# Routed rows packed without gaps and read at tabled offsets, in the first layer of a two-layer network on one Trainium2 core

## The chip, the cores and the metric

The kernel is one program on one core of a Trainium2 chip. The metric is the device time of an execution in microseconds (us); lower is better. Times inside an execution are counted from the start of its span. The program is written by hand as five streams of instructions, one for each engine: SyncE (SP, which here only issues transfers), GpSimd (POOL), TensorE (PE), ScalarE (ACT) and VectorE (DVE). The streams meet only through semaphores.

## What is computed

The input x is 4 x 1024 tokens of 256 numbers, with a context of 4 x 64. Two layers follow each other; the change lies in the first one alone.

```python
x = x + L0_xattn(ctx, layernorm(x))        # memory compressed by a convolution
x = x + L0_ffn(layernorm(x))               # the change is here
x = x + L1_xattn(layernorm(x), ctx, ctx)   # 16 heads
x = x + L1_ffn(layernorm(x))               # gated experts

def L0_ffn(X):                             # E = 8 experts, K = 2, hidden 128
    shared = silu(X @ sW1 + sb1) @ sW2 + sb2
    activation = sqrt(softplus(X @ routing_W.T + expert_bias))
    top_vals, top_idx = top_k(activation, 2)
    combine[token, e] = top_vals where e was chosen, else 0
    y[e] = silu(X @ rW1[e] + rb1[e]) @ rW2[e] + rb2[e]
    return shared + sum over e of combine[:, e] * y[e]
```

The network needs only two of the eight experts for a token, so the kernel sends each token's row to its two experts and computes nothing else.

## The kernel before

The 4096 tokens are 32 tiles of 128 rows, kept in `X` in on-chip memory; `N0` holds the normalized rows. The first feed-forward network is worked in two groups of 16 tiles (`LG = 2`, `LT = 16`). Each group has 40 **slots** of 128 rows (`LS = 40`); a slot belongs to one expert, and the table `eid` names it.

**Sending.** `scores` computes the router's logits, `choose` (L1635) the two best experts, and `places` (L1599) the place of every row in DRAM, such that each expert begins at a multiple of 128 rows. `choose` ends with the square root of the weights, 13 small operations of DVE from L1658 on, and only then increments `rout` (L1663). On that POOL's `send` (L524 to L529) scatters the rows with indirect transfers, one of 128 rows each, 32 for a group, into `XS`. A row is 260 wide: column 256 holds the weight, so the second expert's rows can go only when the first ones have landed and the column has been overwritten (L541). Since a slot's last rows may be gaps, SP first fills `XS` with zeros (L345, L358).

**Slots.** SP's `routed_rows` (L368) loads slot j's rows into one of `XB = 8` buffers `fx` (L383), always from row 128*j, six slots ahead (`AHEAD`), and stores the results `fy` (`YB = 4` buffers) into `YL` (L391). It is one queue: `load(j + 6)`, then a wait until slot j is done, then its store. PE's `routed` (L840) has for each slot two transposes of `fx` (L849), `up` (four products of 128 columns, L670), and `down`: one product of `fh` with the expert's `rw2` and a second one that adds the expert's bias, a matrix of ones times `b2p` (L867). ACT has the silu (L1214) and the scaled copy into `fy`, by column 256 of `fx` (L1220). DVE reads the expert's number into a register (L1679), copies the expert's weights to a fixed place (`fw`, L1682) and the transposed rows out of PSUM (`fxT`, L1684). Around all of it stands the shared expert, `shared(g)`: `shared_up`, a silu, `shared_down` with the same kind of bias product, and the copy out.

**Collecting.** POOL's `collect` (L545) adds the results back with indirect transfers that read `YL` at the rows' slots and accumulate into `X` (L552), 32 for a group.

The order of PE is written out by hand:

```python
for j in range(3, PAIRS):
    fold(j)                 # products of layer 1's weights, ahead of time
shared(0)
scores(1)
ranks(1)
routed(0)
shared(1)
routed(1)
meet()                      # all engines; layer 1's attention follows
```

`bias_low` (L1548) makes the low part of `b2p`: b2p is the bias split in two for the product's number format. `memory_norm` and `memory_add` (L1556) add the compressed memory to `X` and are DVE's work ahead of `scores`.

Of the kernel before, what the change touches and what calls it, by code (L numbers as in the profile page):

```python
# [36 lines left out]
P = 128  # L37
# [41 lines left out]
XB, YB = 8, 4  # L79
# [8 lines left out]
def build(nc, x, ctx_in, conv_w, conv_b, rout_w, rout_b, sw1, sb1, sw2, sb2, rw1, rb1, rw2, rb2,  # L88
          wq, bq, wk, bk, wv, bv, wo, bo, wr, w1, w2, w3, out):
    st = ExitStack()  # L90
    with st:
# [15 lines left out]
        ones_r = ones[:, :].bitcast(F32R)  # L107
# [21 lines left out]
        hot = hot2[:, 0, :]  # L129
        sp_x, sp_e, sp_r = (sb(n, [P, 2, LT]) for n in ("sp_x", "sp_e", "sp_r"))  # L130
# [11 lines left out]
        eid = sb("eid", [P, LA], I32)  # L142
        e_f, left, first_open = (sb(n, [P, E]) for n in ("e_f", "left", "first_open"))
# [7 lines left out]
        minus = sb("minus", [P, 1])  # L151

# [19 lines left out]
        N0 = sb("N0", [P, TILES, XW], stack=s1)  # L172
# [14 lines left out]
        hsh = [cu[:, k, :, :].rearrange("p a n -> p (a n)") for k in range(2)]  # L187
        xT4 = sb("xT4", [P, LQ, DC, QN], stack=s1)
        b2_raw = [[convw_sb[r:r + 1, :, :, :].rearrange("p k c n -> p (k c) n"), CT[r:r + 1, 0:1, :]] for r in (0, 32)]
        sw1_sb = sb("sw1_sb", [P, DC, H0], stack=s1)  # L190
        sw2_sb = sb("sw2_sb", [P, D], stack=s1)
        b2p = sb("b2p", [P, E9, D], F32R, s1)
# [11 lines left out]
        sb("under_w", [P, 4096 - XB * XW - 2 * DC * P - 2 * W1 - 2 * P - YB * D - 2 * QT * D + 2048 + 1952], stack=s2)  # L204
# [10 lines left out]
        def pieces(v, k):  # L215
# [37 lines left out]

        XS = nc.dram_tensor("xs_dram", [LA * P, XW], F32).ap()
# [6 lines left out]
        names = """consts ctx_in u_in x_in0 x_in1 x_in2 x_in3 s_in0 s_in1 s_in2 s_in3 wq_in kvo_in w_in0 w_in1 w_in2 w_in3 w_hi w_lo cols_in rest_in cw_in l1_in zeroed0 zeroed1  # L261
            u_norm q_cs
            pre_t pre_ts wqt_p wqt_sb k_p k_sb v_p v_sb a_p vw_p st_sb st_out00 st_out01 st_out02 st_out10 st_out11 st_out12 st_out20 st_out21 st_out22 st_out30 st_out31 st_out32
            b2_in b2_hi b2_lo b2_zero sw_in rw_in
            l_sa l_sb l_sc2 l_nr l_tp l_xa l_xd l_lg l_lt l_tn l_ev l_su l_hs l_sy l_xu
            f_tp f_xt f_h f_hs f_y f_ys
            l_ga l_gb
# [4 lines left out]
            xs_fill y_in0 y_in1 z_in0 z_in1 z_in2 z_in3 y_out0 y_out1 y_out2 y_out3 m_add stored bar_pe bar_act bar_dve bar_sp""".split()  # L272
        s = {n: sem(n) for n in names}

# [31 lines left out]
        def _(sp):  # L306
# [7 lines left out]
            def memory_rows(b):  # L314

                t0, k = b * BT, S // RATE
                sp.dma_start(N0[:, t0:t0 + 4, 0:D],
                             x[b, k:k + CONV, :].rearrange("(t p) d -> p t d", p=P)).then_inc(s[f"s_in{b}"], 16)
                sp.dma_start(N0[:, t0 + 4:t0 + 7, 0:D],
                             x[b, CONV + S:T - S, :].rearrange("(t p) d -> p t d", p=P)).then_inc(s[f"s_in{b}"], 16)  # L320
                sp.dma_start(N0[0:S, t0 + 7, 0:D], x[b, T - S:T, :]).then_inc(s[f"s_in{b}"], 16)
                sp.dma_start(N0[S:P, t0 + 7, 0:D], ctx_in[b]).then_inc(s[f"s_in{b}"], 16)

# [9 lines left out]
            zeros = zero4[:, :].rearrange("p (a d) -> p a d", a=1)  # L333
            rows_of = [XS[LS * P * g:LS * P * (g + 1), :].rearrange("(p r) d -> p r d", p=P) for g in range(LG)]
            k = LS // PAIRS
# [4 lines left out]
            for routed_, shared_ in b2_raw:  # L340
                sp.dma_start(routed_, rb2.rearrange("(a e) n -> a e n", a=1)).then_inc(s["b2_in"], 16)
                sp.dma_start(shared_, sb2.rearrange("(a e n) -> a e n", a=1, e=1)).then_inc(s["b2_in"], 16)
            for b in (2, 3):
                x_rows(b)
            sp.dma_start(rows_of[0], zeros.to_broadcast([P, LS, XW])).then_inc(s["zeroed0"], 16)  # L345
            sp.dma_start(sw1_sb[:, :, :], sw1.rearrange("(c p) h -> p c h", p=P)).then_inc(s["sw_in"], 16)
            sp.dma_start(sw2_sb[:, :], sw2).then_inc(s["sw_in"], 16)
            for j in range(PAIRS):
# [9 lines left out]
                sp.dma_start(rows_of[1][:, k * j:k * j + k, :], zeros.to_broadcast([P, k, XW])).then_inc(s["zeroed1"], 16)  # L358
# [9 lines left out]
            def routed_rows(g):  # L368

                for done in ("l_sa", "l_sb"):  # L370
                    sp.wait_ge(s[done], 8 * LT * (g + 1))
                sp.wait_ge(s["l_sc2"], 16 * LT * (g + 1))
# [37 lines left out]
            for b in range(1, NB):  # L410
# [8 lines left out]
                if b == 1:  # L419
                    sp.wait_ge(s["consts"], 4)  # L420
# [27 lines left out]
            for i in (0, 2):  # L448
                sp.wait_ge(s["m_add"], QUADS - 3 + i // 2)
                for k in range(2):  # L450
                    sp.dma_start(late_ym(i, k), late_rows(i, k)).then_inc(s[f"z_in{i}"], 16)
# [7 lines left out]
        def _(po):  # L459
# [27 lines left out]
            po.memset(b2p[:, :, :].bitcast(F32), 0.0)  # L487
            po.drain()
            po.sem_inc(s["b2_zero"], 1)
# [8 lines left out]
            po.memset(N0[:, :, D:XW], 0.0)  # L498
# [18 lines left out]
            po.sem_inc(s["consts"], 1)  # L517

# [5 lines left out]
            def send(k, t0, t1, done):  # L524

                for t in range(t0, t1):
                    po.indirect_dma_start(  # L527
                        XS, bass.IndirectOffsetOnAxis(ap=slot[k][:, t:t + 1], axis=0),
                        N0[:, t, :], None).then_inc(s[done], 16)  # L529

            def send_rows(g):

                po.wait_ge(s[f"zeroed{g}"], 16 * (1, PAIRS)[g])
                po.wait_ge(s["rout"], g + 1)
                half = LT // 2
                parts = [(LT * g, "l_sa"), (LT * g + half, "l_sb")]
                for t, done in parts:
                    send(0, t, t + half, done)
                for t, done in parts:
                    po.wait_ge(s[done], 16 * half * (g + 1))  # L540
# [892 lines left out]
        def _(ve):  # L1433
# [165 lines left out]
            def places(n, cols, prefix, totals, tot_, inc_, cm, heads, base, nslots, at, t0, done):  # L1599
# [32 lines left out]
                if done:  # L1632
                    ve.sem_inc(s[done], 1)
# [545 lines left out]
```

## Time and profile before

| | us |
|---|---|
| median of 3 runs | 954.28 (953.29 to 955.18) |
| the profiled execution | 953.61 |
| its span | 951.8 |
| mean granted clock of TensorE | 0.927 of full speed |
| PE busy | 798.9 (84%) |
| DVE, ACT, POOL busy | 538.6, 465.1, 416.2 |
| end of layer 1's preparation (last fold) | 103.5 |
| slots of group 0 | 154.3 to 234 |
| slots of group 1 | 251.2 to 314.3 |
| meeting of all engines | about 318 |

The profile counts 1.8 us less in the span than the execution took. All that follows the meeting at 318 us is the same in both kernels, so the change can be judged by the time of that meeting alone. "Granted clock" is the share of TensorE's full clock that the chip granted in a stretch: 1.00 is 2.4 GHz and 0.50 is 1.2 GHz.

### The profile page before, as it was taken

The page shows a single profiled execution, that of the slowest core. Times are in us where ns is not written, and L with a number is a line of the kernel's source. Part 1 is how long each engine was busy: PE and PEld are TensorE (multiplying, and loading weights), DVE is VectorE, ACT ScalarE, POOL GpSimd, SP SyncE. Part 2 cuts the span into 40 slices and gives each one's busy share as a digit, 9 for nine tenths or more (in the row PEclk, how much of TensorE's full clock was granted, in tenths as well). Part 3 has the DMA queues.
Part 4 walks back from the last instruction along what each step waited for, and adds up shares of the span by engine and source line. Part 5 has one row for each costly group of instructions (what it writes and reads, how often), then busy time and mean ns, then how long its engine had stood idle before and what let it go on. Part 6 is the DMA issues. An engine that isn't in the chain of part 4 may idle for free.

```text
span 951.8 us, 16508 instructions
## 1 busy us (share of the span) xinstructions
PE 798.9 (84%) x4534; PEld 689.7 (72%) x4534; DVE 538.6 (57%) x1426; ACT 465.1 (49%) x1321; POOL 416.2 (44%) x383
## 2 busy tenths in 40 slices
PE   3989964689998589999999986786839999999992
PEld 1646533578777478898988776775729999999991
DVE  5748635343455379889998984463303333355352
ACT  1458532245465477777877774442213333333330
POOL 2202554630785088888453376215562222222221
PEclk9799996799999789999999997599969999999997
DMA  8899964565799664453710324512321222246624
GB/s 266 284 310 317 322 220 123 165 192 180 155 247 219 230 144 85 92 134 76 186 39 13 134 77 154 169 51 90 102 101 57 68 67 68 68 157 203 202 90 154
DMA packets 122114, 143.08 MB, mean 150 GB/s; under 512 B 10391, under 2 KB 113612, under 8 KB 121004
## 3 DMA queue, kind: packets, MB, share of 16 engines
q1 hardware_dynamic: 90520, 92.03, 32.3%
q0 software_dynamic: 19856, 38.95, 15.1%
q10 hardware_dynamic: 11654, 11.05, 3.5%
q8 instruction: 44, 0.72, 0.3%
q14 instruction: 40, 0.33, 0.1%
HBM read 71.28 MB, written 70.71 MB: 149 GB/s over the span
## 4 chain that ended last, share of the span: by engine, by line
PE 48%; DVE 14%; issue 10%; ACT 6%; DVEq 6%; POOL 5%; another core or an unknown queue 4%; DMA 3%; SPq 2%; POOLq 1%; ACTq 0%
PE psum L670 26%; PE psum L1023 5%; PE psum L1028 5%; PE psum L1024 5%; ACT pr L1303 3%; POOL xs_dram L600 3%; DVE nmx L1973 3%; PE psum L1037 2%; PE psum L849 2%; DVEq L1979 2%; DVE sm L1978 2%; PE psum L1009 2%; POOL pr L594 1%; DMA X<-in_x_dram 1%
## 5 line engine op out<-in xcount | busy, mean ns | idle before, releaser
L618 POOL DMA_INDIRECT yk_dram<-ys,L x71 | 68.1, 959 | 219.1 <-ACT ys L1383 217.9
L2092 DVE TENSOR_TENSOR hs<-psum,hs 128x384 f32<-128x384 f32 x71 | 39.7, 560 | 174.1 <-PE psum L1028 122.0
L1023 PE MATMUL psum<-whi,xTh 128*128 x284 | 110.5, 389 | 26.8 <-ACT xTh L1371 21.7
L1303 ACT ACTIVATE pr<-psum,nmx 128x64 f32<-128x64 f32 x512 | 108.2, 362 | 45.3 <-DVE nmx L1973 45.3
L552 POOL DMA_INDIRECT X<-yl_dram,slots_y x64 | 101.3, 1583 | 58.4 <-DMA yl_dram<-fy 36.3
L527 POOL DMA_INDIRECT xs_dram<-N,slots x64 | 65.7, 1027 | 97.1 <-DVEq L1663 60.6
L670 PE MATMUL psum<-w_sb,cz 128*128 x426 | 105.2, 383 | 3.4 <-ACT ys L1383 3.4
L1024 PE MATMUL psum<-wlo,xTh 128*128 x284 | 97.3, 343 | 0.0
L594 POOL TENSOR_TENSOR pr<-pr,sm 128x1024 f32<-128x1024 f32 x32 | 62.5, 1952 | 75.7 <-DVE sm L1980 69.1
L670 PEld LDWEIGHTS psum<-w_sb,cz 128*128 128x128 f32 x426 | 76.3, 193 | 11.8 <-issue 4.3
L600 POOL DMA_INDIRECT xs_dram<-N,slots x64 | 66.6, 1041 | 26.0 <-issue 26.0
L1028 PE MATMUL psum<-whi,xTl 128*128 x284 | 74.9, 345 | 3.6 <-DVE xTl L2110 3.6
L1023 PEld LDWEIGHTS psum<-whi,xTh 128*128 128x128 f32 x284 | 55.0, 194 | 31.6 <-issue 30.0
L670 PE MATMUL psum<-rw_sb,fh 128*128 x160 | 57.1, 440 | 14.7 <-issue 9.7
L1377 ACT ACTIVATE hs<-psum 128x384 f32<-128x384 f32 x71 | 34.9, 491 | 62.2 <-PE psum L1028 44.0
L1383 ACT ACTIVATE ys<-psum,wcol 128x256 f32<-128x256 f32 x71 | 33.6, 474 | 63.6 <-PE psum L670 56.4
L670 PE MATMUL psum<-fxT,fw 128*128 128x128 f32 x320 | 53.4, 292 | 11.2 <-DVE fxT L1684 7.0
L1370 ACT ACTIVATE wcol<-xs 128x1 f32<-128x1 f32 x71 | 14.4, 202 | 96.9 <-PE psum L1009 72.9
L1220 ACT ACTIVATE fy<-psum,fx 128x256 f32<-128x256 f32 x80 | 37.9, 474 | 38.0 <-PE psum L670 27.7
L1024 PEld LDWEIGHTS psum<-wlo,xTh 128*128 128x128 f32 x284 | 55.2, 194 | 1.6
L1028 PEld LDWEIGHTS psum<-whi,xTl 128*128 128x128 f32 x284 | 52.6, 194 | 5.0 <-DVE xTl L2110 4.9
L670 PEld LDWEIGHTS psum<-fxT,fw 128*128 128x128 f32 x320 | 45.1, 204 | 14.3 <-DVE fxT L1684 8.6
(331 smaller groups left out, 1913.8 us busy)
## 6 DMA issues: line engine op xcount, KB each, us to landing
fx<-xs_dram SPq DMA_DIRECT2D x80, 130.0 KB
xs_dram<-fill SPq DMA_DIRECT2D x4, 2600.0 KB
yl_dram<-fy SPq DMA_DIRECT2D x80, 128.0 KB
xs<-xs_dram SPq DMA_DIRECT2D x71, 130.0 KB
wlo<-in_L_ffn_W_dram SPq DMA_DIRECT2D x4, 1536.0 KB, 10.6
ym<-yk_dram ACTq DMA_DIRECT2D x12, 512.0 KB
xs_dram<-cz SPq DMA_DIRECT2D x1, 5200.0 KB, 26.8
xs_dram<-cz SPq DMA_DIRECT2D x8, 650.0 KB
```

The costliest lines, as they stand in the source:

```text
L527: po.indirect_dma_start(XS, bass.IndirectOffsetOnAxis(ap=slot[k][:, t:t + 1], axis=0), N0[:, t, :], None).then_inc(s[done], 16)
L552: po.indirect_dma_start(X[:, t, :], None, YL[b // 2], bass.IndirectOffsetOnAxis(ap=slot_y[k][:, t:t + 1], axis=0), compute_op=ALU.add).the ...
L594: po.tensor_tensor(v, v, sm[n % 2][:, :].rearrange("p (a b) -> p a b", b=1).to_broadcast([P, NHEAD, S]), ALU.mult).then_inc(s["a_pn"], 1)
L600: po.indirect_dma_start(XS, bass.IndirectOffsetOnAxis(ap=slot[k][:, t:t + 1], axis=0), N[:, t, :], None).then_inc(s[done or f"sc{k + 1}"], 16)
L618: po.indirect_dma_start(YK, bass.IndirectOffsetOnAxis(ap=yid[:, j:j + 1], axis=0), ys[j % YB], None).then_inc(s[f"y_out{j % YB}"], 16)
L670: return nc.tensor.matmul(o, l, r, start=start, stop=stop)
L1023: nc.tensor.matmul(o, xTh[b][:, c, :], wh[c], start=c == 0, stop=False)
L1024: nc.tensor.matmul(o, xTh[b][:, c, :], wl[c], start=False, stop=False)
L1028: last = nc.tensor.matmul(o, xTl[b][:, c, :], wh[c], start=False, stop=c == DC - 1)
L1220: act(fy[j % YB], bank[(7, 5)[j % 2]][:, 0:D], ACT.Copy, scale=fx[j % XB][:, D:D + 1]).then_inc(s["f_ys"], 1)
L1303: last = act(pr[b][:, S * h:S * h + S], bank[2 * b + h // 8][:, S * (h % 8):S * (h % 8) + S], ACT.Exp, bias=nmx[:, h:h + 1])
L2092: tt(hs[j % 2], bank[4 + j % 2][:, 0:H1], hs[j % 2], ALU.mult).then_inc(s["e_hg"], 1)
```

## The change

1. **Packing.** A group's 4096 rows stand in `XC[g]` one after the other, without gaps; behind them are 128 rows of zeros. A slot is a window of 128 rows that begins anywhere. Its start stands in a new table `wst`, which DVE computes in `windows(g)`. Rows at the end of a window may belong to the next expert; what they give there is not fetched by anybody. Nothing has to be zeroed but the tail.
2. **SP** reads the start of a window into a register before each load and adds it to the address.
3. **Weights.** Group 0's rows are 256 wide and go out without a weight, 32 scatters in a row as soon as `rout` comes, which is now before the weights are computed. Group 1 keeps the weight in its rows; its scatters wait for `row_scale(1)`, which DVE does after slot 13 of `routed(0)`. The rest of the routing tables of group 1 (`counts`, `windows`, `results`, `combined`) is done behind slots 4, 7, 10 and 16.
4. **Results of group 0** are fetched with plain indirect transfers into six buffers `gy` (`fetch`), and weighed and added there: by DVE (`gathered`, a multiply-add of 128x256, 21 or so beside or ahead of group 1's slots) and by POOL (`weigh`, two operations, for 8 of 32).
5. **Biases.** The slots have no bias product. The weights of a token by expert, `cmb`, are transposed (`combine(g)` on PE and ACT) and multiplied with all experts' biases in `shared_down`, in the place of the former bias product and with the same shape.
6. **Order.** `shared_up` of all four quarters stands before `scores(1)`, `shared_down` behind it. `combine(0)` stands ahead and waits for `b2_lo`, that is for `bias_low`, which now stands behind `memory_add(1)` on DVE.

```diff
@@ sync: routed_rows
 def load(j):
+    row = sp.value_load(wst[0:1, j:j + 1], min_val=0, max_val=ROWS_L)
     if j >= XB:
         sp.wait_ge(s["f_ys"], j - XB + 1)
-    sp.dma_start(fx[j % XB], XS[j * P:j * P + P, :]).then_inc(s[f"xs_in{j % XB}"], 16)
+    sp.dma_start(fx[j % XB][:, 0:(D, XW)[g]], XC[g][bass.ds(row, P), :]).then_inc(s[f"xs_in{j % XB}"], 16)
@@ sync
-sp.dma_start(rows_of[0], zeros.to_broadcast([P, LS, XW])).then_inc(s["zeroed0"], 16)
@@ gpsimd: send_rows
+if g == 0:
+    for k in range(2):
+        send(0, k, 0, LT, "l_s0")
+else:
+    po.wait_ge(s["l_ws"], LG)
@@ gpsimd
+def fetch(i):
+    k, t = place(i)
+    po.indirect_dma_start(
+        gy[i % GB], None, YL[0], bass.IndirectOffsetOnAxis(ap=slot_y[k][:, t:t + 1], axis=0)).then_inc(s[f"l_g{i % GB}"], 16)
+
+def weigh(i):
+    k, t = place(i)
+    po.wait_ge(s[f"l_g{i % GB}"], 16 * (i // GB + 1))
+    po.tensor_scalar(gy[i % GB], gy[i % GB], wl[:, k, t:t + 1], None, ALU.mult)
+    po.drain()
+    po.tensor_tensor(X[:, t, :], X[:, t, :], gy[i % GB], ALU.add).then_inc(s["l_pa"], 1)
@@ gpsimd: after send_rows
+for i in range(4 * BT + 2):
+    if i > 2 * BT + 2 and i % 2:
+        weigh(i - 2)
+    if i < 4 * BT:
+        if i >= GB and (i < 2 * BT + GB or i % 2 == 0):
+            po.wait_ge(s["l_ad"], added(i - GB))
+        fetch(i)
@@ tensor: scores
+else:
+    pe.wait_ge(s["l_hs"], LQ)
+    pe.wait_ge(s["c_sb"], 1)
@@ tensor
+def combine(g):
+    pe.wait_ge(s["c_in"], g + 1)
+    if g:
+        pe.wait_ge(s["f_ys"], LS - 1)
+    else:
+        pe.wait_ge(s["b2_lo"], 1)
+    for q in range(LQ):
+        last = nc.tensor.transpose(bank[7][:, P * q:P * q + P], cmb[:, q, :], ident[:, :])
+    last.then_inc(s["c_tp"], 1)
@@ tensor: down
-mm(o, fh[j % 2], rw2_sb[:, bass.ds(ex, 1), :].rearrange("p a n -> p (a n)"), True, False)
-mm(o, ones_r, b2p[:, bass.ds(ex, 1), :].rearrange("p a n -> p (a n)"), False, True).then_inc(s["f_y"], 1)
+mm(o, fh[j % 2], rw2_sb[:, bass.ds(ex, 1), :].rearrange("p a n -> p (a n)"), True, True).then_inc(s["f_y"], 1)
@@ tensor: the order
-shared(0)
+combine(0)
+for q in range(LQ):
+    shared_up(q)
 scores(1)
-ranks(1)
+for q in range(LQ):
+    shared_down(q)
+    if q == 1:
+        ranks(1)
 routed(0)
@@ vector: routed
+if j == 4:
+    counts(1)
+if j == 7:
+    windows(1)
+if j == 10:
+    results(1)
+if j == 13:
+    row_scale(1)
+if j == 16:
+    combined(1)
+i = j - LS
+if g and 5 <= i < 16:
+    gathered(i)
+if g and 16 <= i < 32 and i % 2 == 0:
+    gathered(i)
@@ vector: the order
 memory_norm(1)
 memory_add(1)
+bias_low()
 scores(1)
```

On SP, in the middle of the slots, two slots' rows of before are these (`fx` is a slot's rows, `yl_dram` its results):

```order
150 L391 DMA yl_dram<-fy 128x256
151 L383 DMA fx<-xs_dram 128x260
152 L391 DMA yl_dram<-fy 128x256
153 L383 DMA fx<-xs_dram 128x260
```

and two slots' rows of the change these (`wst` is the table of starts):

```order
151 L421 DMA yl_dram<-fy 128x256
152 L410 TENSOR_LOAD wst
153 L410 ISA x2
154 L413 ISA
155 L413 DMA fx<-xc_dram 128x256
156 L421 DMA yl_dram<-fy 128x256
157 L410 TENSOR_LOAD wst
158 L410 ISA x2
159 L413 ISA
160 L413 DMA fx<-xc_dram 128x256
```

Each load has a read of the table, a register operation, a check and an address operation ahead of it, in the same queue.

On PE, a slot of before, in the middle of group 0 (`fx` transposed, `up`, the expert's number, `down`, the bias):

```order
118 L849 MATMUL psum<-ident,fx 128x128 x2
119 L670 MATMUL psum<-fxT,fw 128x128 x2
120 L861 TENSOR_LOAD eid
121 L861 ISA x2
122 L670 ISA
123 L670 MATMUL psum<-rw_sb,fh 128x256
124 L670 REGISTER_ALU
125 L670 MATMUL psum<-b2p,ones 128x256
```

and of the change:

```order
115 L924 MATMUL psum<-ident,fx 128x128 x2
116 L733 MATMUL psum<-fxT,fw 128x128 x2
117 L936 TENSOR_LOAD eid
118 L936 ISA x2
119 L733 ISA
120 L733 MATMUL psum<-rw_sb,fh 128x256
```

The bias product is gone. Between the router's last scores and the first slot PE of the change has these rows, of which none but the two with `M` stood there before:

```order
72 L837 MATMUL psum<-ident,convw_sb 128x8 x8
73 L733 MATMUL psum<-sw_sb,cu 128x256
74 L733 MATMUL psum<-b2w,cT 128x256
...
88 L733 MATMUL psum<-b2w,cT 128x256
89 L733 MATMUL psum<-M,upper 128x128
90 L733 MATMUL psum<-M,ones_b 128x128
91 L733 MATMUL psum<-sw_sb,U 128x256
92 L733 MATMUL psum<-b2w,cT 128x256
...
106 L733 MATMUL psum<-b2w,cT 128x256
107 L924 MATMUL psum<-ident,fx 128x128 x4
```

`shared_down` (the pairs of `sw_sb` and `b2w`) has moved from ahead of `scores(1)` to behind it.

## Rows read from the trace of the kernel before

**Rows 1.** Chain of waits from 144 to 320 us, shares by line

```profile
by line: PE psum L670 57.7%; issue 12.5%; PE psum L849 9.5%; DMA fx<-xs_dram 3.3%; another core or an unknown queue 3.2%; SPq L383 1.4%; DVE xstats L1490 1.3%; SPq L391 1.2%; DVE fxT L1684 1.0%; DVEq L1679 0.7%; ACT fh L1214 0.4%; DVE fw L1
```

**Rows 2.** Busy time by stage: span, PE, PEld, DVE, ACT, POOL (count), clock, DMA share, GB/s

```profile
40.00:103.50 63.50, 58.02 (x229) 35.72 (x228) 42.41 (x137) 44.60 (x79) 12.36 (x11) 0.99 1.04 316
...
140.00:154.30 14.30, 1.76 (x7) 0.73 (x7) 10.65 (x43) 3.23 (x5) 3.67 (x5) 0.50 0.33 99
...
204.80:233.90 29.10, 28.82 (x194) 26.35 (x193) 14.93 (x40) 18.57 (x44) 0.00 (x0) 1.00 0.60 180
```

**Rows 3.** Finished slots (ACT, L1220) by stretch: us, busy (count), clock, DMA share

```profile
154.30:203.00 48.70, 7.74 (x17) 0.78 0.54 170
203.00:234.00 31.00, 11.20 (x24) 0.97 0.60 179
251.20:300.00 48.80, 14.21 (x30) 1.00 0.95 218
```

**Rows 4.** Waits from 154 to 234 us: sum, times, longest

```profile
ACT fh L1214 <- remote: 13.2, 4, 5.2
```

**Rows 5.** Timeline of SP's queue in group 0, back to back

```profile
191.22 0.43 SPq L383 DMA_DIRECT2D fx<-xs_dram  x1
191.69 0.45 SPq L391 DMA_DIRECT2D yl_dram<-fy  x1
192.18 0.45 SPq L383 DMA_DIRECT2D fx<-xs_dram  x1
...
193.19 0.43 SPq L383 DMA_DIRECT2D fx<-xs_dram  x1
```

**Rows 6.** Line 1679, DVE's register load: ns least/median/most

```profile
L1679 DVEq TENSOR_LOAD <-eid x80: 298/311/1045, 152.4 to 308.9; - x80
L1679 DVEq FUSED_REGOPS  x80: 190/190/212, 153.0 to 309.2; - x80
```

**Rows 7.** Page, part 5, POOL's accumulating gathers

```profile
L552 POOL DMA_INDIRECT X<-yl_dram,slots_y x64 | 101.3, 1583 | 58.4 <-DMA yl_dram<-fy 36.3
```

**Rows 8.** Timeline of POOL, first two scatters of group 1

```profile
152.84 0.96 POOL L527 DMA_INDIRECT xs_dram<-N,slots  x1 [9.71 <-DVEq L1663]
154.11 0.96 POOL L527 DMA_INDIRECT xs_dram<-N,slots  x1 [0.30 <-issue]
```

**Rows 9.** Timeline of PE: start, length; 256-column products without and with a bias product

```profile
77.48 1.89 PE L670 MATMUL psum<-wo_sb,kvbd 128*128 128x256 f32 x8
79.21 0.38 PE L670 MATMUL psum<-ctxT,wk_sb 128*128 128x256 f32 x1
...
236.64 0.59 PE L670 MATMUL psum<-sw_sb,cu 128*128 128x256 f32 x2
...
237.19 0.59 PE L670 MATMUL psum<-sw_sb,cu 128*128 128x256 f32 x2
```

**Rows 10.** Timeline of DVE: bias split, row weights, and the wait ahead of `scores(1)`

```profile
75.85 2.28 DVE L1552 TENSOR_TENSOR b2p<-convw_sb,b2p 1x2048 fp32r<-1x2048 f32 x1
...
83.75 0.19 DVE L1658 SCALAR_TENSOR_TENSOR sp_x<-m,sp_e 128x32 f32<-128x32 f32 x1
...
87.03 0.17 DVE L1662 TENSOR_TENSOR m<-sp_x,sp_r 128x16 f32<-128x16 f32 x1
...
110.41 2.67 DVE L1578 TENSOR_SCALAR N<-X,mean,rstd 128x256 f32<-128x256 f32 x8 [0.54 <-issue]
...
124.23 0.69 DVE L1585 COPY xT<-psum 128x512 f32<-128x512 f32 x1 [11.15 <-PE psum L766]
```

**Rows 11.** Timeline of PE, end of `shared(0)`, start of `scores(1)`, first `up` of group 0

```profile
104.18 1.99 PE L670 MATMUL psum<-xT,sw_sb 128*128 128x512 f32 x4 [0.69 <-issue]
...
123.02 1.91 PE L766 MATMUL psum<-ident,N 128*128 128x128 f32 x16
...
154.28 1.22 PE L670 MATMUL psum<-fxT,fw 128*128 128x128 f32 x4 [5.67 <-DVE fxT L1684]
```

**Rows 12.** Busy time in the experts of layer 1, columns as in rows 2

```profile
650.00:712.00 62.00, 35.66 (x181) 32.03 (x180) 12.14 (x32) 11.29 (x32) 37.96 (x41) 0.82 0.31 104
```

More of the change, by code:

```diff
@@ L78 @@
 DEEP = 3
-XB, YB = 8, 4
+XB, YB, GB = 8, 4, 6
+ROWS_L = 2 * LT * P
+FETCHED = 4 * BT // GB + 1
 AHEAD = 6
@@ L251, in build @@
         bank = [psum[:, k, :] for k in range(8)]
+        XC = [nc.dram_tensor(f"xc_dram{g}", [ROWS_L + P, (D, XW)[g]], F32).ap() for g in range(LG)]
         XS = nc.dram_tensor("xs_dram", [LA * P, XW], F32).ap()
@@ L833, in shared @@
                 q0 = LQ * g
+                combine(g)
                 shared_up(q0)
@@ L1178, in softplus, with silu, shared_out, combine @@
                 act(sp_e[:, :, :], sp_e[:, :, :], ACT.Ln, bias=1.0).then_inc(s["spd"], 1)
-            def shared(g):
-                def silu(q):
-                    ac.wait_ge(s["l_su"], q + 1)
-                    if q >= 2:
-                        ac.wait_ge(s["l_sy"], q - 1)
-                    act(hsh[q % 2], bank[2 + q % 2], ACT.Silu, bias=b1c[:, E:E9]).then_inc(s["l_hs"], 1)
+            def silu(q):
+                ac.wait_ge(s["l_su"], q + 1)
+                if q >= LQ:
+                    ac.wait_ge(s["l_sy"], q - 1)
+                act(hidden(q), bank[2 + q % 2], ACT.Silu, bias=b1c[:, E:E9]).then_inc(s["l_hs"], 1)
+            def shared_out(q):
+                ac.wait_ge(s["l_sy"], q + 1)
+                if q >= LQ:
+                    ac.wait_ge(s["l_xu"], q - LQ + 1)
+                elif q == 2:
+                    ac.wait_ge(s["st_out00"], 16 * len(range(0, PAIRS, DEEP)))
+                for h, k in enumerate((6, (5, 4)[q // LQ])):
+                    act(ysh[q % LQ][:, 512 * h:512 * h + 512], bank[k], ACT.Copy).then_inc(s["l_ev"], 1)
+            def combine(g):
+                ac.wait_ge(s["c_tp"], g + 1)
+                act(cT[:, :, :], bank[7].rearrange("p (q n) -> p q n", n=P), ACT.Copy).then_inc(s["c_sb"], 1)
+            def shared(g):
                 q0 = LQ * g
+                combine(g)
                 silu(q0)
@@ L1252, in _ @@
             table(1, ACT.Silu)
-            shared(0)
+            combine(0)
+            for q in range(LQ):
+                silu(q)
             table(2, ACT.Ln)
             scores(1)
-            softplus(1)
+            for q in range(LQ):
+                shared_out(q)
+                if q == 1:
+                    softplus(1)
             table(1, ACT.Silu)
@@ L1767, in _ @@
             choose(0)
+            counts(0)
+            windows(0)
+            results(0)
+            row_scale(0)
+            combined(0)
             memory_norm(1)
             memory_add(1)
+            bias_low()
             scores(1)
@@ L1773, in _ @@
             shared_add(LQ)
+            gathered(0)
+            gathered(1)
             shared_add(LQ + 1)
+            for i in range(2, 5):
+                gathered(i)
             routed(1)
```

339 lines of the change are left out of this document (201 added, 138 removed).

## Prediction

> **What bounds the kernel now.** I read the chain of waits first, between 144 and 320 us [rows 1]: more than half of it is PE's line for products, 9.5% its transposes of `fx`, little is DMA or SP. Then the busy time by stage [rows 2]. From 40 to 103.5 us PE is busy for 58 of 63.5 us. The queues are full beside it (share 1.04), with the zeroing of `XS` among them, but PE doesn't wait for them. From 140 to 154.3 PE works 1.8 us of 14.3: it waits for DVE's choice, and its clock falls to 0.50 (1.2 GHz). From 204.8 to 233.9 it is busy 28.8 of 29.1 us, so there PE alone sets the pace. The finished slots by stretch show the two faces of group 0 [rows 3]: 17 slots in 48.7 us (2.86 us each), then 24 in 31.0 (1.29 each). In group 1, 30 slots take 48.8 us (1.63 each) at full clock, with a DMA share of 0.95.
>
> The slow face coincides with the scatters of group 1: they start at 152.84 at a pitch of 1.27 us [rows 8], 32 of them, up to 201. ACT sat for 13.2 us in four waits, the longest 5.2, whose releaser the trace can't name, at an operation that needs only a product of PE [rows 4]. The same picture stands in layer 1, where POOL scatters from 650 to 707: PE is busy for 36 of 62 us, at a DMA share of 0.31, so it is not the transfers' volume [rows 12]. My reading: while POOL issues row scatters back to back, releases between other engines arrive late.
>
> **Part by part.** Everything after the meeting at 318 us is unchanged, so I sum up to there.
>
> *Zeroing (10.4 MB) and the early scatter: 0.* Neither held PE up [rows 2]. Group 0's rows go out about 8 us earlier, but the loads wait for nothing else that late. If PE had waited for the queues, some microseconds of gain would be left.
>
> *Way to the first slot: +2.7 us.* DVE's work between the choice and `memory_add(1)` loses the split of the biases (2.28 and a 0.4 us piece, about 2.7) [rows 10] and gains the windows, result places and `combined`: some 20 small operations at 0.25 us (the row weights, 13 of them, take 83.75 to 87.2, so 0.26 each) and three large ones at 0.5, about 6.3. So DVE is 3.6 us later when it comes to what was at 110.4, less 1 us of small stalls there: 113. Then the new `bias_low`, two operations over 128x1024, 2.4 us (eight rows of 256 columns take 2.67 us [rows 10]): 116. Before, PE started `shared(0)` at 104.18 [rows 11]; now `combine(0)` waits for `bias_low`, and all of `shared_up` behind it. From 116: four transposes and a copy 1.2, four ups at 1.9 (1.99 us for one [rows 11]), the last silu 1.5: `scores(1)` starts at 126.3 in place of 123.02, +3.3. DVE's 11 us of idle time ahead of it [rows 10] are the cover, and this uses it up. Against that, the way from there to `rout` loses the row weights (3.45) and 2 us of small ones, so `rout` comes at about 150 (152.8 before [rows 8]); but four `shared_down` and their copies, 1.4 us each, now lie on it, partly beside DVE. First `up` at 157.0 against 154.28 [rows 11]. Bounds: 0 (all downs beside DVE) to +9 (PE idles 12 us ahead, the clock falls to 0.50 as in 140 to 154, and the ups and scores run at half).
>
> *The bias product in the slots: PE's slot from 1.21 to 1.09 us.* Four products of 256 columns take 1.73 us (77.48 to 79.21), so 0.43 each; product with bias 0.55 (236.64 to 237.19) [rows 9]; 0.12 is what it costs, though its own row says 0.47. At 80 slots this would be 9.6 us, **if PE stayed the bound.**
>
> *SP's queue.* It does not. A load and a store back to back take 0.98 us (191.22 to 193.19 for two) [rows 5]. To each load comes a register read (0.31), a register operation (0.19), a check and an address operation: on DVE that bundle has 0.50 us in its two large pieces [rows 6] and about 0.7 with gaps. SP had none, so DVE's is the nearest row; bounds are 0.50 and 0.80. I take 0.67: 1.65 us a slot. SP is a queue without overlap: the read for slot j+6 stands ahead of the store of slot j, and slot j+4's result needs that store. So 1.65 replaces PE's 1.21 where PE set the pace. A group: 34 rounds of 1.65 (six loads are ahead) 56.1, and filling and draining, six slots at 1.27, 7.6: 63.7 us.
>
> *Group 0: −2.9 us.* Before, 154.28 to 234: 79.7. Now 63.7, and on top: DVE's five pieces behind slots 4 to 16 (11.7 us by the small operations above; the four `fy` buffers, two or three slots, take up most), +3; a PE busy two thirds of the time with a lower clock for a while, +2; the scatters of group 1. Those now begin after slot 13, at about 182, and last 48 us, to the end of the group. Before, they and the clock cost 48.7 − 17 x 1.25 = 27 us over the fast pace [rows 3]; I give the clock's half of that away, since at 2.0 us a slot it hardly passes SP's 1.65, and let the buffers swallow a part of the 13.2 us [rows 4]: +8. Sum 76.7. Bounds: 61 (nothing on top) and 91 (all 27 on top).
>
> *`shared(1)`: +0.7*, `combine(1)`, which waits for the last but one slot.
>
> *Group 1: +3.6 us.* Before 63.1. SP's bound alone gives 63.7; transfers beside it (share 0.95 [rows 3]) cost some on top, less than before, since the fetch no longer accumulates: +3. POOL's gather took 1.58 and a gap of 0.3 [rows 7]; a plain one must lie between the scatter's pitch of 1.27 [rows 8] and 1.88. DVE's `gathered`, 0.5 us a slot, fits beside 1.65.
>
> Sum: 2.7 − 2.9 + 0.7 + 3.6 = +4.1 on the profiled execution's 953.61: 957.7 (against the median of 954.28, +3.4).
>
> A rule that bears on it: the Trainium skill, "DMA: Bandwidth & Descriptors", section "Latency and other measured facts", gives a `tensor_load` a floor of about 600 ns. The trace disagrees: 298 to 311 ns for most. By that floor the round would be 1.95, and the sum, by an estimate, some 20 us more.
>
> **The rivals.**
>
> *A, faster: the slow face of group 0 is gone.* Group 1's scatter waits for the row weights and runs beside a queue that SP paces anyway; each late release is shorter than the three slots that `fy` holds. For it: the longest was 5.2 us, three slots at 1.65. Against it: the same pattern stops everything in layer 1 [rows 12]. Group 0 takes 63.7 to 66, group 1 64: 2.7 − 15 + 0.7 + 0.7 = −11, 943; with SP's bundle at 0.50, 34 x 0.17 x 2 = 12 less, 931. It decides if the scatters cost under some 5 us.
>
> *B, slower by more: the delays come on top of SP's pace.* What SP loses in a delay it can't make up, since it has nothing faster than 1.65. Group 0 at 91 us: 2.7 + 11.5 + 3 + 0.7 + 3.6 = +21.5, 975. For it: 17 slots in 48.7 us.
>
> *C: POOL's fetch becomes the bound in group 1.* A pair of slots needs two gathers and one `weigh`: 2 x 1.88 + 1.5 = 5.3 us against 3.3 of SP. Over 8 pairs that is 16 us, of which six buffers cover 10; +6, 963.
>
> *D: the register read is slow on SP.* Its longest on DVE is 1.045 us [rows 6]; at 0.6 the round is 1.94 and both groups gain 10 us each: 977. The page named above would have it so.
>
> **How the numbers follow.** About 0.2%, 1.9 us, is what a measurement of this kernel can tell from no change. Forecast case, 949 to 965: 0.42; A 0.34; B 0.11; C 0.07; D 0.06. Of the forecast case a fifth falls within or below 0.2%. Faster 0.38, same 0.09, slower 0.53. For 8 in 10 the range has to reach well into A and to the edge of B: 934 to 974. The forecast's own range is 949 to 965.
>
> **What would show it.** SP: register reads at 0.31, a pitch of stores of 1.65 us in both groups, PE waiting for `fx` loads that SP issued late, and PE at two thirds busy. First `up` near 157 us with an idle PE from 103.5 to 116. Scatters of group 1 from 182 to 230, and in them waits of ACT with an unnamed releaser. Group 0 at 77 us, group 1 at 67. The prediction is wrong if stores follow each other at 1.1 to 1.3 us (SP's reads would be hidden), or if the waits with no named releaser vanish (A).

## The result, and the profile after

The changed kernel takes 1003.52 us (median of 10 runs, 997.81 to 1007.15), the kernel before 953.1 us: a ratio of 1.0525, interval 1.0491 to 1.0559. It is 50 us slower. Some executions of any kernel fall into a slower state, and all ratios here compare fast runs alone, so that a ratio can differ from the quotient of the medians beside it, which are of all runs. The forecast was 957.7, with 974 as the upper end: right in sign, wrong by a factor of over ten in size. The profiled execution has a span of 1002.6 us (951.8 before) and a mean granted clock of 0.909 (0.927).

Page of the changed kernel, the lines on busy time, clock, DMA and the chain by line:

```profile
PE 809.4 (81%) x4462; PEld 683.7 (68%) x4462; DVE 557.3 (56%) x1479; ACT 460.5 (46%) x1319; POOL 410.7 (41%) x402
...
PEclk9798599968899789999999999779886999999997
DMA  8845280345547449427361131441321222245434
...
PE 39%; DVE 18%; issue 13%; DVEq 7%; POOL 6%; ACT 6%; another core or an unknown queue 5%; DMA 3%; POOLq 2%; SPq 1%; ACTq 0%
```

The chain between 144 and 372 us, to be held against [rows 1]:

```profile
by line: PE psum L733 34.6%; issue 17.7%; another core or an unknown queue 8.1%; POOL gy L592 6.6%; PE psum L924 4.8%; POOLq L600 2.6%; DMA fx<-xc_dram 2.5%; DVE fxT L1830 2.5%; POOLq L602 2.2%; PE psum L829 1.8%; DMA gy<-yl_dram,slots_y 1.
```

PE's products fell from 58% of it to 35%. "Issue" and the unnamed releaser together rose from 16% to 26%, and POOL's fetch and weighing are new in it.

The same stretches of the clock time as in [rows 2], for the changed kernel (span, PE, PEld, DVE, ACT, POOL, clock, DMA share, GB/s):

```profile
40.00:103.50 63.50, 51.04 (x191) 28.75 (x190) 33.05 (x119) 29.25 (x54) 19.92 (x21) 0.90 0.58 186
103.50:123.00 19.50, 4.12 (x8) 2.35 (x8) 7.49 (x22) 1.63 (x3) 11.99 (x12) 0.50 0.32 114
...
204.80:233.90 29.10, 16.26 (x78) 13.21 (x76) 8.49 (x23) 6.33 (x18) 19.05 (x20) 0.70 0.47 154
```

Between 103.5 and 123 us everything but POOL nearly stands still: PE works 4.1 of 19.5 us, ACT 1.6, DVE 7.5, and the clock is at 0.50 (1.2 GHz). From 40 to 103.5 us PE had done 38 instructions fewer than before (191 against 229).

These are the milestones, by the timelines of PE and ACT. At the meeting of all engines 51.9 us are lost, as much as in the whole span (50.8). They fall in three portions, of 20.7, 14.1 and 15.3 us:

| us | before | after | loss in it |
|---|---|---|---|
| last fold ends | 103.5 | 133.9 | |
| first up of group 0 | 154.28 | 174.96 | 20.7 |
| last result of group 0 starts | 233.4 | 268.1 | 14.1 |
| first result of group 1 | 253.96 | 290.2 | 1.5 |
| last result of group 1 | 313.87 | 365.4 | 15.3 |
| ACT at the meeting | 318.07 | 369.93 | 0.3 |

**Ahead of the first slot.** Group 0's 32 scatters run from 77.49 to 118.8 us without a pause. These are the longest waits between 88 and 136 us (`remote` is the view's word for a releaser that it can't name):

```profile
PEld psum L733 <- issue: 25.1, 12, 9.1
ACT st_r L1231 <- remote: 21.0, 3, 9.9
PE psum L733 <- issue: 19.0, 4, 8.4
ACT kvbd L1217 <- remote: 9.7, 2, 6.4
DVE X L1669 <- issue: 9.3, 1, 9.3
```

For none of these waits, up to 10 us long, does the trace name what ended it. DVE's chain of small operations shows it at the finest grain (timeline of DVE; the bracket is the idle time before):

```profile
98.08 0.17 DVE L1541 SCALAR_TENSOR_TENSOR ta<-rstd,tc 128x16 f32<-128x16 f32 x1 [1.21 <-issue]
99.48 0.18 DVE L1543 TENSOR_TENSOR ta<-ta,rstd 128x16 f32<-128x16 f32 x1 [1.22 <-issue]
```

Such operations are 0.26 us apart in [rows 10]'s stretch; here this pair is 1.4 us apart, near POOL's pitch of 1.28 us, and others of the chain 0.7.

**Slots.** Finished slots by stretch (ACT, L1310: us, busy and count, clock, DMA share, GB/s), against [rows 3]:

```profile
175.00:202.00 27.00, 5.01 (x13) 0.93 0.38 123
202.00:250.00 48.00, 5.38 (x14) 0.75 0.51 166
250.00:268.60 18.60, 5.00 (x13) 0.83 0.41 130
300.00:354.00 54.00, 11.10 (x24) 0.84 0.59 168
```

Group 1's scatters run from 201.8 to 250.2 us. Beside them 14 slots are finished in 48 us, where before it was 17. ACT's longest wait there, 8.83 us, again has no named releaser. This is SP's queue where it goes back to back:

```profile
186.59 0.43 SPq L421 DMA_DIRECT2D yl_dram<-fy  x1
187.78 0.34 SPq L413 DMA_DIRECT2D fx<-xc_dram  x1
188.16 0.43 SPq L421 DMA_DIRECT2D yl_dram<-fy  x1
```

One round is 1.57 us (forecast 1.65, before 0.98 [rows 5]). In group 1 the waits between 286 and 357 us name the new work:

```profile
DVE X L1810 <- DMA gy<-yl_dram,slots_y: 17.7, 5, 4.0
...
POOL gy L599 <- DMA gy<-yl_dram,slots_y: 10.2, 8, 2.7
```

and POOL's timeline shows why: two fetches, the wait for the first to land, a product, a sum.

```profile
320.56 1.02 POOL L592 DMA_INDIRECT gy<-yl_dram,slots_y  x1 [0.79 <-issue]
321.88 0.94 POOL L592 DMA_INDIRECT gy<-yl_dram,slots_y  x1 [0.31 <-issue]
324.77 0.92 POOL L599 TENSOR_SCALAR gy<-gy,wl 128x256 f32<-128x256 f32 x1 [1.95 <-DMA gy<-yl_dram,slots_y]
326.52 0.87 POOL L601 TENSOR_TENSOR X<-X,gy 128x256 f32<-128x256 f32 x1 [0.82 <-issue]
328.18 1.02 POOL L592 DMA_INDIRECT gy<-yl_dram,slots_y  x1 [0.79 <-issue]
```

This turn, for two slots, takes 7.6 us. It is the longest of the regular ones: from 314.14 to 352.26 us POOL makes six turns, 6.35 us each.

### The profile page after: what moved, and what is told of

Same layout as the page of the kernel before. It is cut to its first block, busy times and chain, and to the rows that moved or that the text cites. A ratio compares the mean times of both kernels' runs of the same rounds, so it can differ in the third digit from the quotient of the medians.

```text
span 1002.6 us, 16804 instructions
## 1 busy us (share of the span) xinstructions
PE 809.4 (81%) x4462; PEld 683.7 (68%) x4462; DVE 557.3 (56%) x1479; ACT 460.5 (46%) x1319; POOL 410.7 (41%) x402
## 4 chain that ended last, share of the span: by engine, by line
PE 39%; DVE 18%; issue 13%; DVEq 7%; POOL 6%; ACT 6%; another core or an unknown queue 5%; DMA 3%; POOLq 2%; SPq 1%; ACTq 0%
PE psum L733 19%; PE psum L1102 5%; PE psum L1107 5%; PE psum L1103 5%; ACT pr L1392 4%; POOL xs_dram L663 3%; DVE nmx L2146 3%; PE psum L1116 2%; DVE sm L2151 2%; PE psum L1088 2%; POOL gy L592 1%; DVEq L2152 1%; DVE xstats L1579 1%; POOL pr L657 1%
## 5 line engine op out<-in xcount | busy, mean ns | idle before, releaser
L567 POOL DMA_INDIRECT xc_dram<-N,slots x64 | 63.8, 997 | 146.6 <-DVEq L1803 83.0
L733 PE MATMUL psum<-fxT,fw 128*128 128x128 f32 x320 | 58.8, 313 | 27.5 <-DVE fxT L1830 22.9
L663 POOL DMA_INDIRECT xs_dram<-N,slots x64 | 65.7, 1027 | 26.6 <-issue 26.6
L733 PE MATMUL psum<-rw_sb,fh 128*128 x160 | 61.7, 473 | 16.9 <-issue 9.4
L733 PEld LDWEIGHTS psum<-fxT,fw 128*128 128x128 f32 x320 | 49.2, 219 | 32.9 <-DVE fxT L1830 27.4
L1304 ACT ACTIVATE fh<-psum,fw 128x128 f32<-128x128 f32 x80 | 29.5, 368 | 74.2 <-PE psum L733 40.2
L611 POOL DMA_INDIRECT X<-yl_dram,slots_y x32 | 50.4, 1574 | 7.5 <-issue 6.1
```

Of the source, the lines that this page charges most:

```text
L567: po.indirect_dma_start(XC[g], bass.IndirectOffsetOnAxis(ap=slot[k][:, t:t + 1], axis=0), N0w[:, t, 0:(D, XW)[g]], None).then_inc(s[done], 16)
L611: po.indirect_dma_start(X[:, t, :], None, YL[1], bass.IndirectOffsetOnAxis(ap=slot_y[k][:, t:t + 1], axis=0), compute_op=ALU.add).then_inc ...
L663: po.indirect_dma_start(XS, bass.IndirectOffsetOnAxis(ap=slot[k][:, t:t + 1], axis=0), N[:, t, :], None).then_inc(s[done or f"sc{k + 1}"], 16)
L733: return nc.tensor.matmul(o, l, r, start=start, stop=stop)
```

## The experiments

The experiments ran on five chips, each with runs of the kernel before on the same chip. The time of before differs between them (medians 952.2, 966.6, 967.1, 953.3 and 966.7 us), so ratios are compared, or traces. "First up" is the start of group 0's first `up` in PE's timeline.

### Is it the missing zero traffic?

The fill returns to the changed kernel (`a_zeroed`; its first half is shown, the second goes back between the folds, and SP's loads wait for both):

```diff
+sp.dma_start(rows_of[0], zeros.to_broadcast([P, LS, XW])).then_inc(s["zeroed"], 16)
 sp.dma_start(sw1_sb[:, :, :], sw1.rearrange("(c p) h -> p c h", p=P)).then_inc(s["sw_in"], 16)
```

> The changed kernel with the zero fill of the old row store put back at its old places in SP's queue (10.4 MB that nothing needs any more). Theory Q (full queues shield the rest of the chip from a burst of row scatters; the change lost that shield by removing the fill): DVE's small operations during group 0's scatters go back to a pitch of 0.25 us, the last fold ends near 104 us instead of 134, the first up of group 0 falls from 175.0 to 155 to 160 us, and the whole is 15 to 20 us faster than the changed kernel, about 985 us. Rival S (the burst delays the others whatever the queues do, and before the delays fell on other work): no gain, or a few us slower for the added traffic, 1000 to 1006.

Measured: 1005.66 us, 1.0551 (1.0506 to 1.0596); last fold 133.4, first up 172.7. Its stretches (columns as above) show full queues and the stall side by side, the first row with group 0's scatters just begun:

```profile
75.00:88.00 13.00, 13.00 (x53) 9.69 (x51) 10.24 (x41) 8.45 (x16) 8.68 (x9) 1.00 1.11 357
88.00:100.00 12.00, 5.54 (x10) 1.68 (x8) 2.73 (x17) 2.13 (x4) 9.05 (x10) 0.67 1.09 377
```

At a DMA share of 1.09 PE works 5.5 of 12 us, as in the change (6.2 at 0.46). Theory Q falls. The reverse test in the old kernel (`b_zerolate`; these lines are taken from between the folds):

```diff
 sp.wait_ge(s["l_nr"], LQ + 1)
+for j in range(PAIRS):
+    sp.dma_start(rows_of[1][:, k * j:k * j + k, :], zeros.to_broadcast([P, k, XW])).then_inc(s["zeroed1"], 16)
```

> The kernel before with the second half of its zero fill moved from between the folds to behind them, so that group 0's scatters (from 88 us) meet queues that are not full until about 112 us. Theory Q: DVE and PE now stall between 88 and 112 us, the last fold ends 5 to 15 us later than 103.5, the whole is 5 to 15 us slower, 958 to 968. Rival S: within 2 us of before, or faster, since the folds' stores have the queues to themselves.

Measured: 953.34 us, 1.0017 (0.9954 to 1.0079), first up 153.6: nothing. The queues were emptier but not empty (share 0.90 from 88 to 100 us), so this alone would have been weak evidence.

### Is it the unbroken row of scatters?

In `a_spaced`, at most two of group 0's scatters are under way:

```diff
-for k in range(2):
-    send(0, k, 0, LT, "l_s0")
+for i in range(2 * LT):
+    done = ("l_s0", "l_s0b")[i % 2]
+    if i > 1:
+        po.wait_ge(s[done], 16 * (i // 2))
+    send(0, i // LT, i % LT, i % LT + 1, done)
```

> The changed kernel with at most two of group 0's scatters under way at once (each waits for the one before the last). Pitch 1.6 to 2.0 us in place of 1.28, so the last one is out at 130 to 140 us, still ahead of the first slot. If it is the density of the burst that delays the others, DVE gets through between two scatters: first up at 155 to 165 us, whole 10 to 20 us faster than the changed kernel. If a scatter delays the others whenever one is under way, however spaced, the stall lasts as long or longer: no gain, 1000 to 1010.

Measured: 981.1 us, 1.0304 (1.026 to 1.0348), 22 us faster than the change. The last fold ends at 101.9 and the first up starts at 153.3, before's 154.28: the whole first portion is gone. The other two stay: group 0's slots take 93.1 us, group 1's 75.8.

> The changed kernel with group 0's 32 scatters in four rows of eight, each row waiting until the one before has landed; inside a row they go back to back at 1.28 us. Theory L (it is the length of the unbroken row that does harm, from some ten on): last fold at 100 to 108 us, the whole 17 to 24 us faster than the changed kernel, like the version with two under way. Rival D (harm comes with the density within the row): stalls in the second half of each row, last fold at 115 or later, gain under 12 us.

`a_paused` (four rows of eight, each waiting for the one before to land): 984.14 us, 1.0275 (1.0156 to 1.0393), last fold 108.8, first up 157.4. Rows of eight at full density do little harm here: ACT still has four waits without a named releaser (7.4 us, the longest 2.7), and the first up is 4 us later than in `a_spaced`, on another chip.

> The changed kernel with group 0's rows 260 wide instead of 256 (1040 bytes instead of 1024), sent in the same row of 32. Theory L: no difference, the last fold ends at 130 to 135 us, whole within 4 us of the changed kernel. Rival W (a row of 1024 bytes makes the bursts harmful): last fold near 104, whole 15 to 25 us faster than the changed kernel.

`a_wide`: 1008.74 us, 1.0473 (1.0391 to 1.0555), last fold 132.1, first up 176.3. The width of a row made no difference clear of the noise.

The decisive one is the reverse, `b_row32`: the old kernel with the old rows and zero fill, and group 0's row unbroken. With the waits for landing it leaves out the copies of the second weight column and their drains, so its second experts' results carry the wrong weight:

```diff
 for t, done in parts:
+    if g == 0:
+        send(1, t, t + half, "l_sc2")
+        continue
     po.wait_ge(s[done], 16 * half * (g + 1))
```

> The kernel before with group 0's 32 scatters in one unbroken row, without the two pauses for landing and without the second weight column (so the second experts' results of group 0 carry the first one's weight). All else as before, the zero fill too. Theory L (the change's loss ahead of the first slot comes from the unbroken row): DVE's small operations and the folds stall as in the changed kernel, first up 8 to 20 us later than in before, whole 8 to 20 us slower than before. Rival F (it is what the row meets: in the change it begins 10 us earlier and falls on three more folds and on DVE's row statistics, in before on the shared expert): within 4 us of before.

Measured: 973.82 us, 1.0204 (1.0122 to 1.0287), first up 175.2. The scatters run from 88.5 to 130.8; this is what the engines waited for between 105 and 130 us:

```profile
ACT wq_sb L1202 <- remote: 17.2, 1, 17.2
PE psum L673 <- issue: 15.9, 2, 15.2
```

ACT has one wait of 17.2 us, at a copy whose products PE had finished at 110.5 by its timeline; it ends at 126, with the row nearly out. What is gone from the old kernel are two pauses that look idle. This is the first, in POOL's timeline of before:

```profile
109.14 0.96 POOL L527 DMA_INDIRECT xs_dram<-N,slots  x1 [0.30 <-issue]
110.09 0.21 POOL L541 COPY N<-m 128x8 f32<-128x8 f32 x1
117.20 0.98 POOL L527 DMA_INDIRECT xs_dram<-N,slots  x1 [6.89 <-issue]
```

The copy starts right behind the last scatter, so the wait for landing cost nothing; the 6.9 us stand behind the copy, at its drain (6.0 in the second pause). Without the two pauses the first slot comes where the change has it. So an unbroken row of 32 costs the 21 us in the old kernel too (theory L), and rival F, which had at most 4 us for it, falls. Which part of a pause helps this run doesn't tell: `a_spaced` and `a_paused` have waits for landing and no drain.

> The changed kernel with about 1 us of small operations of POOL between group 0's scatters and no wait for landing: pitch about 2.3 us, the last out near 150. If the others get through in the gaps of POOL (density), last fold at 100 to 106 us as with two under way, first up 153 to 158. If what counts is how many scatters are under way unlanded, the same, since each lands in about 2 us. If it is the number in an unbroken row regardless of gaps, last fold over 115.

`a_gapped` (six memsets with drains between scatters): 1067.99 us, 1.1203 (1.1124 to 1.1282). The expectation missed: the rest of POOL's operations stand behind the first one's drain, idle for 1.4 to 4.6 us, the pitch became 4.9 us, and the scatters lasted until 231 us, with the first up at 237.9. The last fold ended at 103.0, so at this pitch nobody was held up; but since each scatter had landed before the next (landing took 2.4 us, at most 5.6), it doesn't tell gaps of POOL from scatters unlanded. That stays open.

### The slots of group 0

> The kernel before with its first layer's scatters spaced in the same way as in the spaced version of the change (at most two under way). Theory L (a long unbroken row of scatters holds up what goes between the other engines, from some ten scatters on; the change made the row 32 long where it had been 16 and 8 with pauses): the slots of group 0, which took 79.6 us beside the burst of group 1, take 58 to 68 us, since the burst there was 16 long too; whole 10 to 20 us faster than before, 933 to 943. Rival (the change's own scatters are the trouble, by the narrower row or by the packed target, and those of before do no harm): within 3 us of before.

`b_spaced` (the same alternating waits in both groups of the old kernel): 941.83 us against 966.64, 0.9741 (0.9683 to 0.9798). Group 0's slots take 58.9 us from the first up to the last result (168.5 to 227.4), where before's trace has 79.1 and `b_nobias`, with before's scatters on the same chip, 81.5. So some 20 us of the old kernel's group 0 were this stall too. The spacing also has a price: group 0's scatters last until 163 us (143 before), and the first up waits for rows that can be loaded only then.

> The kernel before with only group 1's scatters spaced (at most two under way); group 0's stay as they were. Spacing both delayed the first up of group 0 from 154.3 to 168.5 us and still gained 2.6%. By theory L the first up is at 154 again and group 0's slots take about 59 us: the whole is 3.0 to 4.5% faster than before. Rival: group 0's own scatters, back to back, cost as much as their spacing; then 2.6% again.

`b_spaced1`, group 1 alone: 943.59 us, 0.9852 (0.9756 to 0.9948); slots of group 0 in 63.9 us. The 3.0 to 4.5% expected were not reached.

> A second look at the kernel before with only group 1's scatters spaced, in one profile: the same trace within 3 us.

The same kernel a second time: 946.08 us in one run, 61.1 us for the slots. The first up was at 164.7 and 169.5 in the two traces, not at 154: on these chips it was late in `b_tabled` and `b_nobias` (164.1, 167.8) as well, where nothing ahead of it was touched. So the part of the expectation on the first up can't be judged. Beside group 0's row of 16, `b_nobias` has waits without a named releaser of 7.6 us (PE, at 113 us) and 4.4 (ACT), `b_tabled` two of 3.0 and 3.7 (ACT); the longest in before's trace there is 3.3. So the old kernel's own row of 16 may stall more on some chips than on others; whether this is what makes before slower there isn't shown.

> The kernel before with one thing added: SP reads a register from a table before each of the 80 loads and adds it to the address (the table used is that of the experts' numbers, so the rows loaded are not the slots' and the results are not the reference's). The prediction's round of SP: 1.65 us for a slot; the change's trace shows 1.56. Theory SP (it sets the pace where nothing else is slow): the 24 fast slots of group 0 go from 1.29 to 1.56 us each, +6 us; group 1 from 63.1 to 64 to 67; whole 7 to 12 us slower than before, 960 to 965. Rival (it is hidden in the pace of the slots): within 2 us of before.

`b_tabled` puts SP's register read into the old kernel's loads; two lines between these, a wait, stay as they are:

```diff
+row = sp.value_load(eid[0:1, j:j + 1], min_val=0, max_val=E - 1)
 ...
-sp.dma_start(fx[j % XB], XS[j * P:j * P + P, :])
+sp.dma_start(fx[j % XB], XS[bass.ds(row, P), :])
```

Measured: 983.31 us, 1.0182 (1.0123 to 1.0242), 17 us slower where 7 to 12 were expected. SP's queue runs back to back:

```profile
221.22 0.34 SPq L384 DMA_DIRECT2D fx<-xs_dram  x1
221.60 0.43 SPq L392 DMA_DIRECT2D yl_dram<-fy  x1
222.79 0.34 SPq L384 DMA_DIRECT2D fx<-xs_dram  x1
```

The round is 1.57 us, and from 216 to 250 us, where POOL is quiet, 22 slots take 34 us (1.55 each). So SP sets the pace, as forecast. Group 0 takes 90.3 us (81.5 in `b_nobias` on the same chip): behind a slow stretch nothing is fast enough to catch up.

> The kernel before without the bias product in the slots, so the routed experts' output bias is missing from what it computes. By the prediction 0.12 us of PE in each slot: the fast slots of group 0 go from 1.21 to 1.10 us each, the whole is 3 to 8 us faster, 945 to 950. Rival: ACT or DVE take over as the bound at once and it is within 2 us of before.

`b_nobias`: 964.2 us against 966.64, 0.9959 (0.9922 to 0.9997). The 3 to 8 us expected were not reached (2.4). Where PE is full, the last 16 results of group 0 follow each other at 1.21 us on average, against 1.27 in before's trace: half of the 0.12 us forecast. The gain is small, at the edge of what these runs can tell from none.

### The slots of group 1

In `a_dveweighs` DVE weighs and adds all fetched results, and POOL's part of that, not shown here, is gone:

```diff
-if g and 16 <= i < 32 and i % 2 == 0:
+if g and 16 <= i < 32:
     gathered(i)
```

> The changed kernel with all 32 fetched results weighed and added by DVE, one a slot, none by POOL. Theory P (in group 1 POOL's turn of two gathers and one weighing, 6.0 us for two slots, is the bound): POOL's pitch falls to 1.3 us, the slots of group 1 take 64 to 70 us instead of 78, whole 8 to 14 us faster, about 991. Rival: SP's round of 1.56 us and late releases bound group 1 anyway: 1 to 4 us faster.

Measured: 998.18 us, 1.0484 (1.044 to 1.0527), 5 us faster than the change and not 8 to 14. The trace is clearer than the total: first to last result of group 1 in 63.2 us, 75.2 in the change, so 12 us came back; but this execution was 3 us later at the first up and 2 us slower in group 0 already. So POOL's turn accounts for 12 of the 15 us in group 1 (theory P); the size in the total missed the expected range.

### Mended, and mended on both sides

> The change with both groups' scatters spaced and all results weighed by DVE. Against the version with group 0 spaced alone (1.030 of before): group 0's slots fall from about 85 to about 64 us, group 1's from 78 to 66. If the three causes add up, 0.99 to 1.00 of before; if SP's round of 1.56 us costs more than its arithmetic, 1.00 to 1.02.

`a_best` (both groups spaced, DVE weighs all): 962.52 us, 1.0028 (0.9981 to 1.0075). Group 0's slots take 73.7 us, where about 64 were expected and `a_spaced` had 93.1. 31.2 us lie between its last result and group 1's first (20.6 before): group 1's scatters, spaced, last until 239 and its rows can't be loaded sooner. `a_early` makes group 1's row weights ahead of slot 0:

```diff
 choose(1)
+row_scale(1)
 routed(0)
```

> The change with both groups' scatters spaced and all results weighed by DVE (1.003 of before), and now group 1's row weights made ahead of slot 0 in place of behind slot 13. Group 1's scatters begin at 160 instead of 180 us and end before the slots of group 0 do, so the 31 us between the last result of group 0 and the first of group 1 fall to 21: whole 8 to 10 us faster than that version, 0.990 to 0.996 of before.

`a_early`: 946.71 us against 953.3, 0.9936 (0.9903 to 0.9969). The gap is 22.1 us. This is the first version of the change that beats the old kernel, by 0.6%.

> The kernel before with the scatters of both layers spaced, at most two under way. The first layer alone gave 0.974. In layer 1 PE was busy 36 of 62 us beside the burst at 650 to 712 us; spaced, 10 to 20 us of that come back: 0.955 to 0.965 of before. Rival: POOL, which does attention's scaling between those scatters, comes later by its own waits and gives it back: 0.97 to 0.98.

With layer 1's scatters spaced too, the old kernel takes 935.46 us, 0.9848 (0.9777 to 0.9919). The stretch of [rows 12], which in this run holds 25 scatters instead of 32:

```profile
650.00:712.00 62.00, 50.99 (x259) 45.98 (x258) 16.68 (x44) 16.38 (x46) 34.78 (x38) 0.91 0.32 105
```

PE is busy 51 us instead of 36, and what follows the meeting is some 10 us shorter (623.9 us, 633.7 before). The total missed the expectation (0.955 to 0.965) and its rival (0.97 to 0.98). The version with the first layer alone had 0.974 on another chip, and the two never ran on one, so what layer 1's spacing adds to the total isn't shown.

> The repaired change (both groups' scatters spaced, all weighing on DVE, group 1's row weights ahead of slot 0) with layer 1's scatters spaced too. The repaired change gave 0.994 of before, and layer 1's spacing took about 10 us off what follows the meeting in the old kernel: 0.980 to 0.985. Behind or level with the old kernel spaced in both layers.

> The kernel before with both layers' scatters spaced, once more, on the same chip and beside the run above: 0.975 to 0.985 of before. If the packing were worth anything once the stalls are gone, the run above would be the faster one; by SP's round of 1.56 us against PE's 1.21 this one is level or faster by up to 8 us.

On one chip, with 966.72 for before, the mended change (`a_early` with layer 1's scatters spaced) takes 952.64 us, 0.9882 (0.9818 to 0.9947), and the old kernel, mended in the same way, 945.8 us, 0.9821 (0.9765 to 0.9877). The intervals of the ratios overlap, but the traces go one way: from the first up to the last result 72.4 against 60.4 us in group 0, and from first to last result 65.3 against 58.5 in group 1. The old kernel with spaced scatters is the fastest found, 1.8% faster than before on this chip and 1.5% on the other.

## Why the prediction was wrong

**The step that failed first: "Zeroing (10.4 MB) and the early scatter: 0."** Of the scatter I asked only who needs its rows. I had read the same phenomenon behind group 1's row and behind layer 1's [rows 4, 12], and named it in the prediction; but I had it tied to the slots, and did not put the new row of 32 against the folds and DVE's preparation, which it now met. The change takes two waits for landing out of that row, each with a copy and a drain, and the prediction says nothing of them. It cost about 21 us, by `a_spaced` and `b_row32` both. The half of the term on the zero fill was right (`a_zeroed`, `b_zerolate`). The sum for this place, +2.7 us to the first up, was some 4 us too long beside that: without the stall (`a_spaced`) `scores(1)` starts at 123.1, where I had 126.3, and the first up comes at 153.3, where I had 157.0.

**Group 0's slots: forecast −2.9, measured +14.1.** The mechanism was named, its size was wrong. The term was that the buffers swallow a part of the delays beside group 1's scatters: +8. It measured 19, the 93.1 us of `a_spaced` against the 73.7 of `a_best`, which up to there differ in the spacing of group 1's scatters (and in the chip). In the old kernel spacing gave 20. SP's pace was right (1.57 us), but the delays come on top of it nearly in full: the buffers swallow next to nothing. Also the 13 slots ahead of the scatter took 27 us in the change (2.1 each, 5.6 us more than 13 rounds of 1.65), with four of DVE's inserted pieces beside them, where I had +3 for all five. That these pieces are the cause is not shown. Rival B (all on top) had group 0 at 91 us; it took 93. It had got 0.11.

**Group 1: forecast +3.6, measured about +15.** Rival C, POOL's turn, was 12 of it (`a_dveweighs`); it had 0.07 and a price of +6. I had 5.3 us for two slots, from two gathers at 1.88 and 1.5 for the weighing. It was 6.35 on average: the plain gathers were cheap (0.97 and a gap of 0.3), but POOL waits for a fetch to land just before weighing, and the two operations of weighing took 0.92 and 0.87 plus gaps. DVE, whose stream also feeds the slots, waits 17.7 us for fetched results in all.

**What held.** SP as the bound, with 1.57 against 1.65 us a round. The Trainium skill, "DMA: Bandwidth & Descriptors", section "Latency and other measured facts", has a floor of about 600 ns for a `tensor_load`; SP's 80 reads in the change had a median of 268 ns. The measurement decides, and rival D was rightly given little. `shared(1)`: +0.7 forecast, +1.5 found. The bias product, 0.12 us a slot by the forecast, held by half (1.27 to 1.21 us where PE is full).

Each of three rivals was priced alone, and the upper end of the range was the price of one of them. They don't exclude each other. B and C together with the +2.7 would have given 981; the other 21 us were in no case at all. The chances for the direction don't follow from those of the cases either: four fifths of 0.42 and B, C and D make 0.58 for slower, where 0.53 stands. That the sign came out right was luck in part: the largest single loss stood in the sum as 0.

## What to carry to other kernels

Treat a long unbroken row of indirect scatters as a cost for everything beside it, not only for whoever needs the rows: with at most two under way the old kernel became 1.5 to 2.6% faster, although POOL's own work took longer. Rows of eight with a wait for landing between them were tried in the change alone, and served nearly as well. When a diff removes a wait, ask what the pause was good for. When several rivals can all be true, their prices belong into the range together; and a queue made the bound takes away the slack that hid everything else.

## What was not expected of the hardware

While POOL issues a long row of scatters at a pitch of 1.28 us, PE, ACT and DVE stand in waits that the trace can't put down to anything, nearly to the row's end: single waits of 17.2 us (`b_row32`) and 9.9 us (the change), and DVE's dependent small operations 0.7 to 1.4 us apart instead of 0.26. In the change it began ten to twelve scatters into the row, in `b_row32` after some 16, in before's group 1 after about 7. Rows of eight with a wait for landing between them did little harm (`a_paused`, 2.7 us for the longest such wait), but beside the two rows of eight at the end of before's group 1, 3.0 us apart, ACT still waited up to 3.1 us. Full or empty queues (DMA share 1.09 and 0.46) and the width of a row made no difference. My reading, that releases between the engines arrive late, fits all this, but no run shows what is shared, or whether it is the number of scatters unlanded that counts. A drain of POOL right behind a scatter made the pitch 4.9 us (`a_gapped`).
